# The last two units of a two-layer 1x1 convolution as a sixth Strassen pair

## What was changed

Unit 30 joins SHARED, so that units 30 and 31 are a pair of 84 matmuls instead of 96, and BY_DMA, which leaves out the last pair only, now takes in units 28 and 29. In the new pair x22 comes before t3 and t4 and goes to a fourth group of banks; c12 is x22 added to a new sum u4 = t1 + t2. The last output is (30, 3), from t4; its tanh is taken in two halves into the free t3 buffer. Cut to its core:

```diff
 COUNTED_UP_TO = [sum(map(len, COUNTED[:k])) for k in range(KT + 1)]
-SHARED = (19, 21, 24, 26, 28)
+SHARED = (19, 21, 24, 26, 28, 30)
 PRODUCTS = (("x11", None, 0), ("t1", 0, 1), ("t2", 1, 0), ("x21", None, 2), ("t3", 2, 0), ("t4", 4, 0), ("x22", 3, 1))
 PRODUCT = {product[0]: product for product in PRODUCTS}
+
+
+LAST = UNITS - 2
+LAST_PRODUCTS = (*PRODUCTS[:4], ("x22", 3, 3), *PRODUCTS[4:6])
 W_SPLITS = tuple((m, j) for m in range(5) for j in range(2))
...
 KEPT = ("x11", "t2", "t3")
 COMBINED = ("c11", "c22", "c12")
+COMBINED_LAST = ("c11", "u4", "c12", "c22")
...
             steps += [(v, k, o) for o in range(KT) for v in (u, u + 1) for k in range(KT)]
         elif u == CHUNKS:
             steps += [(v, k, o) for k in range(KT) for v in (u, u + 1) for o in range(KT)]
-        elif u == UNITS - 1:
-            steps += [(u, k, o) for o in range(KT) for k in range(KT)]
         elif u in SHARED:
-            steps += [(u, (name, j), o) for name, *_ in PRODUCTS for o in range(2) for j in range(2)]
+            steps += [(u, (name, j), o) for name, *_ in (LAST_PRODUCTS if u == LAST else PRODUCTS) for o in range(2) for j in range(2)]
         elif u not in (CHUNKS - 1, CHUNKS + 1) and u - 1 not in SHARED:
             steps += [(u, k, o) for k in range(KT) for o in range(KT)]
...
     item_count = {item: n + 1 for n, item in enumerate(items)}
     outputs = [(u, o) for u, k, o in steps if k == KT - 1]
     for u in SHARED:
-        at = next(n for n, output in enumerate(outputs) if output[0] > u)
-        outputs[at:at] = [(u, 0), (u, 1), (u, 2), (u + 1, 2), (u, 3), (u + 1, 3), (u + 1, 0), (u + 1, 1)]
+        at = next((n for n, output in enumerate(outputs) if output[0] > u), len(outputs))
+        outputs[at:at] = [(u, 0), (u, 1), (u + 1, 0), (u + 1, 1), (u + 1, 2), (u, 2), (u + 1, 3), (u, 3)] if u == LAST else [(u, 0), (u, 1), (u, 2), (u + 1, 2), (u, 3), (u + 1, 3), (u + 1, 0), (u + 1, 1)]
     output_count = {output: n + 1 for n, output in enumerate(outputs)}
     slots = {item: n % KT if n < SHORT_RING else (n - SHORT_RING + KT) % SLOTS for n, item in enumerate(items)}
     slot_before = {item: next((i for i in reversed(items[:n]) if slots[i] == slots[item]), None)
                    for n, item in enumerate(items)}
-    last_output = (UNITS - 1, KT - 1)
     last_use = {(u, k): step_count[u, k, o] for u, k, o in steps}
...
         def opens(u, k):
             if u in SHARED:
-                return k in (("x11", 0), ("t1", 0), ("x21", 0))
+                return k in (("x11", 0), ("t1", 0), ("x21", 0)) or (u == LAST and k == ("x22", 0))
             return k == 0 or (u in KEPT_AFTER and k == KEPT_AFTER[u] + 1)
...
                 return None
             if name in ("t2", "t3", "t4"):
                 return product_kept, keep_count(u, {"t2": "x11", "t3": "t2", "t4": "t3"}[name], o)
-            if name == "x22":
+            if name == "x22" and u != LAST:
                 return combined, combine_count(u, "c22", o)
             return None
...
         def combine_count(u, name, o):
-            return 2 * len(COMBINED) * pair(u) + 2 * COMBINED.index(name) + o + 1
+            return 2 * len(COMBINED) * pair(u) + 2 * (COMBINED_LAST if u == LAST else COMBINED).index(name) + o + 1
         def t_count(u, name, j):
...
         def sum_of(name, o):
-            return {"x11": held[:, 0, o], "c11": held[:, 0, o], "t2": held[:, 1, o], "c12": held[:, 1, o],
+            return {"x11": held[:, 0, o], "c11": held[:, 0, o], "t2": held[:, 1, o], "u4": held[:, 1, o],
+                    "c12": held[:, 1, o],
                     "t3": third_sum[:, o], "c22": third_sum[:, o]}[name]
...
@@ -470,17 +475,21 @@
                 c = chunk_of(u)
                 if u in BY_DMA:
                     continue
-                if u < UNITS - 1:
-                    sp.wait_ge(*sum_made(u, 1 if u - 1 in SHARED else KT - 1))
+                if u < LAST:
+                    sp.wait_ge(*sum_made(u, KT - 1))
                     sp.dma_start(out[c].rearrange("k p t -> p k t"), ring[:, :, c]).then_inc(stored, 16)
-                else:
-                    for o in range(KT - 1):
-                        sp.wait_ge(*sum_made(u, o))
-                        sp.dma_start(out[c, o], ring[:, o, c]).then_inc(stored, 16)
-                    for h, half in enumerate(HALF_CHUNKS):
-                        sp.wait_ge(half_added, h + 1)
-                        sp.dma_start(out[c, KT - 1, :, half], ring[:, KT - 1, c, half]).then_inc(stored, 16)
-            sp.wait_ge(stored, 16 * (CHUNKS - len(BY_DMA) - 1 + KT - 1 + len(HALF_CHUNKS)))
+            c = chunk_of(LAST)
+            sp.wait_ge(*sum_made(LAST, 1))
+            sp.dma_start(out[c, 0:2].rearrange("k p t -> p k t"), ring[:, 0:2, c]).then_inc(stored, 16)
+            sp.wait_ge(*sum_made(LAST + 1, 1))
+            sp.dma_start(out[c + 1, 0:2].rearrange("k p t -> p k t"), ring[:, 0:2, c + 1]).then_inc(stored, 16)
+            for u, o in ((LAST + 1, 2), (LAST, 2), (LAST + 1, 3)):
+                sp.wait_ge(*sum_made(u, o))
+                sp.dma_start(out[chunk_of(u), o], ring[:, o, chunk_of(u)]).then_inc(stored, 16)
+            for h, half in enumerate(HALF_CHUNKS):
+                sp.wait_ge(half_added, h + 1)
+                sp.dma_start(out[c, KT - 1, :, half], ring[:, KT - 1, c, half]).then_inc(stored, 16)
+            sp.wait_ge(stored, 16 * (CHUNKS - len(BY_DMA) - 2 + 5 + len(HALF_CHUNKS)))
         @block.gpsimd
...
                 pe.matmul(bank, w_of(u, k, o, 0), x_lo(s), start=False, stop=False, skip_group_check=resumes(u, k))
                 pe.matmul(bank, w_of(u, k, o, 0), x_hi(s), start=False, stop=closes(u, k),
                           skip_group_check=resumes(u, k)).then_inc(steps_done, 1)
-
-            u, o = last_output
-            l, cols = layer_of(u), slice(o * P, (o + 1) * P)
-            pe.wait_ge(*bank_read(u, 0, o))
-            for h, half in enumerate(HALF_CHUNKS):
-                bank = half_bank(h)
-                if h:
-                    pe.wait_ge(*sum_made(u - 1, o))
-                for k in range(KT):
-                    s = slots[u, k]
-                    pe.matmul(bank, w_lo[l][:, k, cols], x_hi(s)[:, half], start=k == 0, stop=False)
-                    pe.matmul(bank, w_hi[l][:, k, cols], x_lo(s)[:, half], start=False, stop=False)
-                    matmul = pe.matmul(bank, w_hi[l][:, k, cols], x_hi(s)[:, half], start=False, stop=k == KT - 1)
-                matmul.then_inc(half_done, 1)
         @block.scalar
...
                 high_at(n + 20)
             during_plain(CHUNKS + 1, items.index((CHUNKS + 2, 0)) - KT)
-            for u in range(CHUNKS + 2, UNITS):
+            for u in range(CHUNKS + 2, LAST):
                 if u in SHARED:
                     during_pair(u, items.index((u, ("x11", 0))))
                 elif u - 1 not in SHARED:
                     during_plain(u, items.index((u, 0)))
-            for o in range(KT - 1):
-                squash(UNITS - 1, o)
+
+            u, n = LAST, items.index((LAST, ("x11", 0)))
+            high_at(n + 7)
+            keep_product(u, "x11", 0)
+            squash_each((u - 1, 0), (u - 1, 1))
+            keep_product(u, "x11", 1)
+            highs_at(n + 8, n + 12)
+            keep_product(u, "t2", 0)
+            highs_at(n + 12, n + 14)
+            keep_product(u, "t2", 1)
+            squash_each((u, 0), (u, 1), (u + 1, 0))
+            keep_product(u, "t3", 0)
+            squash(u + 1, 1)
+            keep_product(u, "t3", 1)
+            squash_each((u + 1, 2), (u, 2), (u + 1, 3))
+            act.wait_ge(steps_done, step_count[u, ("t4", 1), 1])
             for h, half in enumerate(HALF_CHUNKS):
-                act.wait_ge(half_done, h + 1)
-                act.activation(half_bank(h), half_bank(h), ACT.Tanh,
+                act.activation(half_tanh_of(h), bank_of(u, ("t4", 1), 1)[:, half], ACT.Tanh,
                                bias=bias[:, tile(1, KT - 1):tile(1, KT - 1) + 1]).then_inc(half_tanh, 1)
...
             def combine(u, name, o):
-                product, kept = {"c11": ("x21", "x11"), "c22": ("t1", "t3"), "c12": ("x22", "t2")}[name]
-                dve.wait_ge(product_kept, keep_count(u, kept, o))
+                if u == LAST and name == "c12":
+                    product, kept = "x22", "u4"
+                    dve.wait_ge(combined, combine_count(u, "u4", o))
+                else:
+                    product, kept = {"c11": ("x21", "x11"), "c22": ("t1", "t3"), "c12": ("x22", "t2"), "u4": ("t1", "t2")}[name]
+                    dve.wait_ge(product_kept, keep_count(u, kept, o))
                 dve.wait_ge(steps_done, step_count[u, (product, 1), o])
                 dve.tensor_tensor(sum_of(name, o), bank_of(u, (product, 1), o), sum_of(kept, o), ALU.add)\
...
                 if u - 2 in SHARED:
                     combine(u - 2, "c12", 0)
                     combine(u - 2, "c12", 1)
-                    if u - 2 == SHARED[-1]:
```

(48 more changed lines are left out.)

## The computation

```python
def _L1_conv_ref(X, W, b):
    return jnp.tanh(jnp.einsum('btsd,do->btso', X, W) + b)
...
    x = x + _L0_conv_ref(_gn(x), L0_conv_W, L0_conv_b)
    x = x + _L1_conv_ref(_gn(x), L1_conv_W, L1_conv_b)
    return x
```

## Baseline

| | before |
|---|---|
| median of 3 runs | 364.32 us (363.86 to 364.37) |
| the profiled execution | 364.11 us |
| its span, slowest core | 362.3 us (cores 361.3 to 362.3) |
| TensorE matmul busy | 356.6 us (98%), 1572 matmuls |
| VectorE busy | 310.9 us (86%) |
| ScalarE busy | 236.7 us (65%) |
| GpSimd busy | 100.4 us (28%) |
| granted TensorE clock | 1.00 |

### Profiler output for the unedited kernel

The page is one execution under the profiler, slowest core; times in us unless marked ns, Lnnn a source line. Parts: engine busy times, 40 slices in busy tenths (PEclk is TensorE's granted clock), DMA queues, the critical chain, the costliest instruction groups (busy, mean ns, idle before and its releaser), DMA issues.

```text
span 362.3 us, 4676 instructions; the slowest of 8 cores (361.3 to 362.3 us)
## 1 busy us (share of the span) xinstructions
PE 356.6 (98%) x1572; PEld 294.0 (81%) x1572; DVE 310.9 (86%) x557; ACT 236.7 (65%) x376; POOL 100.4 (28%) x91
## 2 busy tenths in 40 slices
PE   8999999999999999999999999999999999999996
PEld 6877888788888888888888888888888888888885
DVE  1699898899999999999569989999977799997852
ACT  2569948774678555346436369968896789898532
POOL 0041714000006990008785200012322232331100
PEclk9999999999999999999999999999999999999999
DMA  7999998131400333330000003337766777667494
GB/s 205 322 318 309 304 310 292 31 118 59 174 2 0 116 118 117 116 118 1 0 2 0 0 2 116 116 118 89 87 87 88 162 100 114 90 87 89 58 303 162
DMA packets 23784, 44.36 MB, mean 122 GB/s; under 512 B 2128, under 2 KB 2384, under 8 KB 23760
## 3 DMA queue, kind: packets, MB, share of 16 engines
q1 hardware_dynamic: 19152, 35.66, 29.9%
q0 software_dynamic: 4608, 8.39, 17.5%
HBM read 18.88 MB, written 25.17 MB: 122 GB/s over the span
## 4 chain that ended last, share of the span: by engine, by line
PE 80%; SPq 10%; DMA 4%; ACT 2%; DVE 1%; issue 1%; ACTq 0%
PE acc L593 27%; PE acc L594 27%; PE acc L595 27%; SPq L449 10%; DMA ring<-x 4%; ACT unused_terms L626 2%; SPq L455 1%; ACT late_sums L689 0%; DVE input_stats L876 0%; PE acc L609 0%; PE acc L608 0%; PE acc L607 0%; DVE x_parts L1025 0%; ACT x_parts L647 0%; ACT acc L867 0%
## 5 line engine op out<-in xcount | busy, mean ns | idle before, releaser
L593 PE MATMUL acc<-x_parts,w_lo 128*128 128x512 f32 x388 | 151.3, 390 | 1.3 <-DVE w_lo L944 1.3
L595 PE MATMUL acc<-x_parts,w_hi 128*128 128x512 f32 x388 | 151.0, 389 | 0.0
L594 PE MATMUL acc<-x_parts,w_hi 128*128 128x512 f32 x388 | 151.0, 389 | 0.0
L593 PEld LDWEIGHTS acc<-x_parts,w_lo 128*128 128x128 f32 x388 | 72.8, 188 | 18.2 <-DVE x_parts L1025 2.1
L647 ACT ACTIVATE x_parts<-ring,moments 128x512 fp32r<-128x512 f32 x79 | 54.3, 718 | 50.5 <-PE acc L595 32.2
L595 PEld LDWEIGHTS acc<-x_parts,w_hi 128*128 128x128 f32 x388 | 72.8, 188 | 15.2
L594 PEld LDWEIGHTS acc<-x_parts,w_hi 128*128 128x128 f32 x388 | 72.8, 188 | 14.8
L1025 DVE SCALAR_TENSOR_TENSOR x_parts<-ring,moments,x_parts 128x512 fp32r<-128x512 f32 x88 | 74.8, 879 | 8.3 <-ACT x_parts L647 6.7
L557 POOL DMA_DIRECT2D out<-ring x32 | 28.4, 1120 | 100.2 <-ACT ring L710 53.6
L884 DVE BATCH_NORM_STATS2 sum_stats<-ring 128x6 f32<-128x512 f32 x64 | 40.5, 676 | 4.0 <-POOL ring L499 4.0
L710 ACT ACTIVATE acc<-acc,bias 128x512 f32<-128x512 f32 x49 | 31.4, 659 | 14.0 <-PE acc L595 13.7
(11 more groups left out here) (97 smaller groups left out, 422.8 us busy)
## 6 DMA issues: line engine op xcount, KB each, us to landing
ring<-x SPq DMA_DIRECT2D x64, 256.0 KB, 12.0
out<-ring SPq DMA_DIRECT2D x15, 1024.0 KB, 4.6
out<-ring POOLq DMA_DIRECT2D x32, 256.0 KB, 5.2
w_raw<-w SPq DMA_DIRECT2D x8, 256.0 KB, 10.8
out<-ring SPq DMA_DIRECT2D x3, 256.0 KB, 2.1
out<-ring SPq DMA_DIRECT2D x2, 128.0 KB, 1.7
bias<-b SPq DMA_DIRECT2D x1, 4.0 KB, 11.5
```

Of the source, the lines that this page charges most:

```text
L593: pe.matmul(bank, w_of(u, k, o, 1), x_hi(s), start=opens(u, k), stop=False, skip_group_check=resumes(u, k))
L594: pe.matmul(bank, w_of(u, k, o, 0), x_lo(s), start=False, stop=False, skip_group_check=resumes(u, k))
L595: pe.matmul(bank, w_of(u, k, o, 0), x_hi(s), start=False, stop=closes(u, k), skip_group_check=resumes(u, k)).then_inc(steps_done, 1)
```

## Forecast, written ahead of the run

The prediction took TensorE, so the number of matmuls and what runs behind the last one, as the bound through the second layer: 364.32 - 2.9 + 0.45 + 0.3 = 362.2 us, range 361.4 to 363.4.

## Measured

Run time went up by 2.5%.

The changed kernel took 374.04 us (median of 4 runs, 373.54 to 374.33), the kernel before 364.35 us (median of 4, 363.86 to 364.39). The ratio of the runs is 1.025, with a 95% interval of 1.022 to 1.028: slower, where faster was forecast.

A forecast was written before the change was run, and what follows sets the result against it.

The forecast's parts named there:

- the one on the fifth pair: Fifth pair prepares its successor at 89% VectorE load; its eight adds go to accumulating transfers, with no time charged.
- Matmuls saved: On TensorE, twelve matmuls fewer (2.72 us) and the half-width loss of 0.16 us gone: gain 2.9 us.
- no stall in the new pair: Inside the new pair of units 30 and 31, no stall was expected; no time was added for one.
- Additions behind the last matmul: At the end, VectorE adds the last half some 1.4 us behind the last matmul: 0.45 us worse.
- The queue of the last plain stores: At the end, the last 1 MB is issued within about 2 us; its queue may cost another 0.3 us.
- the 2.1 us of the sum: Whole kernel: net gain from 364.32 - 2.9 + 0.45 + 0.3 = 362.2 us.
- The other side named in the forecast: VectorE too late for t3 or t4's low parts, last stores queued 3 us more: about 365.2 us; slower by over 0.2%, chance 0.03.

## Review

### Why the prediction was wrong

**The main cause.** The kernel waits at its end for the accumulating transfers of the fifth pair (units 28 and 29), and these are late. GpSimd's queue takes one every 3.0 us on the slowest core (15 between 300.79 and 345.89 us), while pairs that follow one another make one every 2.4 us (eight in 19 us), so it falls further behind with each: the last transfers of the third, fourth and fifth pair were issued 6, 15 and 26 us after the tanh that they add. The last one was issued at 368.05 us, 26 us after its tanh, though all arithmetic was over at 358.82 us. With those eight transfers left out the kernel took 362.82 us, against 374.04 us. What limited the queue was the room for its descriptors, the entries that tell the DMA engines what to move: with 1792 bytes of each partition for them instead of 1024, and all transfers kept, the last transfer was issued under 4 us after its tanh and the kernel took 362.97 us.

**The step that failed** is the one on the fifth pair: it said that the pair's "eight adds go to accumulating transfers", and gave them no price. The forecast counted what this spared VectorE and did not ask whether the queue could take eight more, nor when the last would land, though the kernel waits for it. The trace of before could have told: its last accumulating transfer was issued some 15 us after its tanh, at about 337 us, hidden by 22 us of two plain units. The change takes the hiding away on both sides, eight more transfers behind and 2.9 us less of matmuls ahead. With only the fifth pair's adds moved to the queue, and units 30 and 31 left plain, the spans of cores 4 to 7 were already 371.2 to 375.6 us, where the kernel before had 364.0 to 370.1 us on the same cores of that chip. The backlog is needed too: with the fourth pair's eight transfers left out and the fifth pair's kept, the last was issued by 354.06 us on core 4, whose span ended 3.8 us after its last addition, in place of 13.8 us in the changed kernel. How much of the loss is this backlog, and how much the slower queue beside the last stores (8.5 us without an issue, the longest gap), is not known.

**Matmuls saved, 2.9 us, and no stall in the new pair: right.** TensorE waited for nothing in it (no wait from 330 us on). With the eight transfers left out the last matmul ended, as a mean over the cores, 2.8 us earlier than before, and the last addition at 357.40 us instead of 359.73 us, 2.33 us earlier; the forecast had 2.9 less 0.45, or 2.45 us.

**Additions behind the last matmul, 0.45 us: right.** On the slowest core of the run without the eight transfers they end at 357.86 us, 1.4 us after the last matmul (which starts at 356.10 us and takes 0.39 us), as forecast; before it was 0.95 us. (The forecast put an addition at 0.62 us; the row that it names has two in 1.28 us, 0.64 us each, which changes nothing in the sum.)

**The queue of the last plain stores, 0.3 us: too small.** From the last addition to the end of the span it was 3.24 us without the eight transfers, against 2.20 us before (means over the cores), so 1.04 us. The stores of the pair, 2.1 MB, are issued within 6.4 us, the last 1 MB in 2.8 us and not in about 2; the 256 KB ones took 2.6 us to land instead of 2.1, the 128 KB ones 2.6 instead of 1.7. This is why even without the late queue the gain is less than the 2.1 us of the sum: 1.8 us by the medians, 1.3 us by the mean span of the cores (361.93 to 360.64 us).

**The other side named in the forecast** was VectorE late for t3 or t4 and a longer queue of stores, 365.2 us. VectorE was not late, for TensorE did not wait in the new pair; the loss of 9.7 us came from GpSimd's queue, which the forecast did not look at. Once the queue had its room, the time of 362.97 us lay within the forecast's range of 361.4 to 363.4 us.

The DMA page of the Trainium skill ("DMA: Bandwidth & Descriptors", in "SWDGE vs HWDGE vs iDMA") says that an accumulate can only be issued from GpSimd, and that the descriptors of such transfers lie in rings in SBUF; the first would explain why the adds all share this one queue, and no run here tests it. The runs agree on the second: taking 768 bytes more of each partition for them moved the last issue from 368.05 to about 344.5 us. The same page ("Issuing engines are not separate DMA queues") says that transfers of all issuing engines interleave on the same 16 DMA engines; the trace agrees: plain stores of 256 KB took 6.8 us to land beside the late transfers and 2.6 us without them.

### What to carry to other kernels

Before work is moved to a queue that is "free", compare how often it is fed with how often it serves, and look at how late its last item is issued already: a lag that grows with each block is hidden only as long as something plain follows. When a change shortens what follows, that slack goes too. If a queue never issues more than a few in a row (three here) and the engines behind it idle in between, look at its buffer before its bandwidth.

### What the runs showed of the hardware

- An accumulating transfer cost the DMA engines about 2.5 times what a plain one of the same size did. In the changed kernel 40 of 256 KB took 21.4% of 16 engines' span of 372.6 us, which is 2.0 us of all 16 for each; the plain transfers, loads and stores, took 29.5% for 35.66 MB, which is 0.8 us for 256 KB.
- With 1024 bytes of each partition for descriptors never more than three were issued in a row; with 1792 bytes four were, and two more 0.42 us later. GpSimd needed about 0.9 us for the issue of each.
- With accumulating transfers among the stores, full DMA engines moved 172 to 182 GB/s (359 to 362 us); the plain stores of the pair alone moved 373 to 383 GB/s (356 to 359 us, the eight transfers left out).
- In the changed kernel TensorE's granted clock fell to 0.50, the lower of its two levels (1.2 GHz), only after the matmuls had ended (they end at 357.45 us on the slowest core, and the clock is 0.50 from 363 us on); the mean clocks of 0.983 to 0.989 of its cores are a sign of the idle end, not a cause.
